# First attention in row pairs: two heads share TensorE's rows, two head groups take turns

### Which function is being tuned?

```python
Q, K, V = (heads(WQ), heads(WK), heads(WV))          # x: (1, 2048, 128), 16 heads of 8
score = jnp.einsum('bhqd,bhkd->bhqk', Q, K) / jnp.sqrt(jnp.asarray(D_K, x.dtype))
score = score + mask                                  # -inf above the diagonal
score = score - jnp.max(score, axis=-1, keepdims=True)
score = jnp.exp(score)
score = score / jnp.sum(score, axis=-1, keepdims=True)
out = jnp.einsum('bhqk,bhkd->bhqd', score, V)
```

### What was edited?

Pieces and scores are laid out for pairs of heads. Even heads take rows 0 to 63 and odd heads rows 64 to 127, with eight of the nine products of parts (8 x 8 = 64 rows). The ninth product and the two rows of the maximum lie in a shared "last place". A piece for one head is now one matmul of 64 rows with the eight products, and the pieces of two heads follow each other. A score of the second kind is two matmuls of 64 rows that add into one bank: the eight products, then the last place. The causal mask of a piece is added by two matmuls of 64 rows instead of one of 128.

The scores have four PSUM banks (one for each head), and pieces, turned maxima and turned outputs share a ring of three. The copies of the maxima rows and of the value sums go from VectorE to ScalarE. The items of two groups now take turns, in an order of their own. The clears cover only the last places, and the first loads go by group and chunk, in more DMAs. Pieces are spread over the units by their width, half of them ahead of a unit's scores and half behind.

```diff
...
-    ROWS = 96
+    RT = 64
+    MAXROW = 32
+    RING = 3
...
-        KS = sb("KS", [P, 2, HG, S], BF16)
-        QS = sb("QS", [P, 2, HG, S], BF16)
+        KS = sb("KS", [P, 2, 4, S], BF16)
+        QS = sb("QS", [P, 2, 4, S], BF16)
...
-        mhl = sb("mhl", [P, CT, HG, 2], BF16)
+        mhl = sb("mhl", [P, CT, P], BF16)
+        mcols = mhl[:, :, MAXROW:RT + MAXROW].rearrange("p t (o r) -> p t o r", o=2)[:, :, :, 0:2 * HG].rearrange(
+            "p t o (h c) -> p t o h c", c=2)
...
+        KPARTS, QPARTS = (0, 1, 2, 0, 1, 2, 0, 1), (0, 1, 2, 1, 2, 0, 2, 0)
+        KLAST, QLAST = 2, 1
...
+        def last_row(j):
+            pr, o = divmod(j, 2)
+            return (RT + 2 * HG if o else 0) + DK * pr
+        def max_row(j):
+            return (RT if j % 2 else MAXROW) + 2 * j
...
+        PART_LOADS = [2 * len(runs_of(KPARTS)) + 2 * len(runs_of(QPARTS)), 2 * HG]
+        def eight_loads(b, first, lo, hi):
+            for k, dst, seq in ((1, KS, KPARTS), (0, QS, QPARTS)):
+                for row, a, n in runs_of(seq):
+                    for o in range(2):
+                        at = RT * o + row
+                        yield (dst[at:at + DK * n, b, 0:2, lo:hi],
+                               qk_dram[k, first + o:first + HG:2, a:a + n, :, lo:hi].rearrange(
+                                   "j a d s -> (a d) j s"))
+        def last_loads(b, first, lo, hi):
+            for j in range(HG):
+                rows = slice(last_row(j), last_row(j) + DK)
+                yield KS[rows, b, 2 + j // 2, lo:hi], qk_dram[1, first + j, KLAST, :, lo:hi]
+                yield QS[rows, b, 2, lo:hi], qk_dram[0, first + j, QLAST, :, lo:hi]
+        def head_loads(w, b, first, lo, hi):
+            return (eight_loads, last_loads)[w](b, first, lo, hi)
...
-        items = [(0, c) for c in range(CH)] + [(g, c) for g in range(1, GROUPS) for c in reversed(range(CH))]
+            return 16 * (HG + sum(PART_LOADS) * (g // 2))
+        items = [(0, 0), (1, 0), (0, 1), (1, 1), (0, 2), (0, 3), (1, 2), (1, 3),
+                 (2, 3), (2, 2), (3, 3), (3, 2), (2, 1), (3, 1), (2, 0), (3, 0)]
...
+        def both(a):
+            return [('piece', 2 * a), ('piece', 2 * a + 1)]
+        ring_order = ([e for a in range(piece_end[0]) for e in both(a)] + [('maxima', 0)]
+                      + [e for u in range(UNITS) for e in [e for a in hosted(u) for e in both(a)] + turns[u]]
+                      + [('output', ITEMS - 1)])
+        ring = {e: i for i, e in enumerate(ring_order)}
+        def ring_bank(e):
+            return HG + ring[e] % RING
...
+            sp.wait_ge(heads_free[0], 1)
+            load_ones(0)
             store_parts(0)
             store_parts(1)
-            sp.wait_ge(heads_free[0], 1)
             sp.wait_ge(qk_stored[0], 16 * 6)
-            load_heads(0, 0, 0, CW, first_loaded[0])
+            load_heads(0, 0, 0, 0, CW, a_rows[0][0])
             store_parts(2)
-            load_ones(0)
             store_parts(3)
             for stored in qk_stored:
                 sp.wait_ge(stored, 16 * 6 * 2)
-            load_heads(0, 0, 2 * CW, S, first_loaded[2])
+            load_heads(0, 0, 0, CW, S, a_rows[0][1])
             sp.wait_ge(heads_free[1], 1)
             load_ones(1)
-            load_heads(1, HG, 0, S, heads_loaded[1])
+            load_heads(1, 1, HG, 0, CW, b_rows[1][0])
+            load_heads(1, 0, 0, CW, S, b_rows[0][1])
+            load_heads(0, 1, HG, CW, S, a_rows[1][1])
+            load_heads(1, 1, HG, CW, S, b_rows[1][1])
...
-            clear(KS, 0)
+            link(clear(KS, 0, 2, 4))
...
+                pattern(ident2[rows, :, :], 0, [[RT, 2], [-1, P]], 1, ALU.not_equal, 1.0)
+                pattern(causal2[rows, :, :], 0, [[RT, 2], [-1, P]], 1, ALU.is_ge, MASKED)
...
-            clear(KS, 1)
-            clear(QS, 1)
-            clear_values(1).then_inc(heads_free[1], 1)
+            link(clear(KS, 1, 2, 4))
+            clear(QS, 1, 2, 3).then_inc(heads_free[1], 1)
             pool.wait_ge(heads_free[1], 1)
+            link(clear_values(1))
...
-            act.wait_ge(qk_stored[1], 16 * 6)
-            for dst, src in head_loads(0, 0, CW, 2 * CW):
-                act.dma_start(dst, src).then_inc(first_loaded[1], 16)
+            act.wait_ge(qk_stored[0], 16 * 6)
+            for dst, src in head_loads(1, 0, 0, 0, CW):
+                act.dma_start(dst, src).then_inc(b_rows[0][0], 16)
+            for dst, src in head_loads(0, 1, HG, 0, CW):
+                act.dma_start(dst, src).then_inc(a_rows[1][0], 16)
+            def maxima_rows(it):
+                g, c = items[it]
+                act.wait_ge(m_turned, it + 1)
+                mps = ps[:, ring_bank(('maxima', it)), :].bitcast(BF16)
+                for o in range(2):
+                    rows = slice((MAXROW, RT)[o], (MAXROW, RT)[o] + 2 * HG)
+                    act.activation(QS[rows, g % 2, 2, CW * c:CW * c + CW], mps[rows, 0:CW], ACT.Copy)\
+                       .then_inc(m_rows, 1)
+            def copy_item(it):
+                act.wait_ge(pv_done, first_unit[it + 1])
+                if it == 0:
+                    for s in qk_stored:
+                        act.wait_ge(s, 16 * 6 * 2)
+                act.activation(oT[:, it % 2, :], ps[:, 7, :], ACT.Copy).then_inc(o_copied, 1)
...
+                if kb == 2 and it > 0:
+                    copy_item(it - 1)
...
+                    act.wait_ge(b_ready[j % 2], n // 2 + 1)
+                    act.activation(pT[:, u % 3, j, off:CW], ps[:, n % HG, off:CW], ACT.Exp, scale=SCALE)\
...
-            def score_piece(a):
-                it, qi, j, kc = pieces[a]
+            def ring_turn(e):
+                if ring[e] >= RING:
+                    what, n = ring_order[ring[e] - RING]
+                    if what == 'piece':
+                        pe.wait_ge(a_maxed, n + 1)
+                    elif what == 'maxima':
+                        pe.wait_ge(m_rows, 2 * n + 2)
+                    else:
+                        pe.wait_ge(o_normed, n + 1)
+                return ring_bank(e)
+            def score_pieces(a):
+                it, qi, pr, kc = pieces[a]
                 g, c = items[it]
-                w = CW if kc < c else P * (qi + 1)
-                if a >= 3:
-                    pe.wait_ge(a_maxed, a - 2)
-                o = ps[:, 3 + a % 3, 0:w]
-                ins = mm(o, QS[0:ROWS, g % 2, j, P * (CT * c + qi):P * (CT * c + qi) + P],
-                         KS[0:ROWS, g % 2, j, CW * kc:CW * kc + w], True, kc < c)
-                if kc == c:
-                    ins = mm(o[:, w - P:w], identb[:, :], causal[:, :], False, True)
-                ins.then_inc(a_ready, 1)
-            def bank6_read(what, it):
-                before = turn_order.index((what, it)) - 1
-                if before >= 0:
-                    last, n = turn_order[before]
-                    pe.wait_ge(m_rows if last == 'maxima' else o_normed, n + 1)
+                w = piece_width(a)
+                if a == first_piece[it]:
+                    if g < 2:
+                        pe.wait_ge(a_rows[g][c > 0], 16 * PART_LOADS[0])
+                    elif it == of_group[g][0]:
+                        pe.wait_ge(heads_loaded[g % 2], heads_there(g))
+                for o in range(2):
+                    rows = slice(RT * o, RT * o + RT)
+                    to = ps[:, ring_turn(('piece', 2 * a + o)), 0:w]
+                    ins = mm(to, QS[rows, g % 2, pr, P * (CT * c + qi):P * (CT * c + qi) + P],
+                             KS[rows, g % 2, pr, CW * kc:CW * kc + w], True, kc < c)
+                    if kc == c:
+                        for r in range(2):
+                            ins = mm(to[:, w - P + RT * r:w], ident2[rows, r, :], causal2[rows, r, RT * r:P],
+                                     False, r == 1)
+                    ins.then_inc(a_ready[o], 1)
...
-            def scores(u, j):
+            def scores(u, pr):
                 it, kb = units[u]
                 g, c = items[it]
                 off = P * max(0, kb - CT * c)
-                n = HG * u + j
-                if n >= 3:
-                    pe.wait_ge(b_exped, n - 2)
-                mm(ps[:, n % 3, off:CW], KS[0:ROWS + 2 * HG, g % 2, j, P * kb:P * kb + P],
-                   QS[0:ROWS + 2 * HG, g % 2, j, CW * c + off:CW * c + CW]).then_inc(b_ready, 1)
-            def values(u, j):
+                if kb == 0 and pr == 0:
+                    if g < 2:
+                        pe.wait_ge(b_rows[g][c > 0], 16 * PART_LOADS[1])
+                        pe.wait_ge(heads_loaded[g], heads_there(g))
+                for w in range(2):
+                    if kb == 0 and pr == 0 and w == 1:
+                        pe.wait_ge(m_rows, 2 * it + 2)
+                    for o in range(2):
+                        j = 2 * pr + o
+                        n = HG * u + j
+                        if w == 0 and n >= HG:
```

(126 more changed lines are left out.)

92 lines of the change are left out of this document (32 added, 60 removed).

### What does the profiler show before the change?

The page is one execution under the profiler, slowest core; times in us unless marked ns, Lnnn a source line. Parts: engine busy times, 40 slices in busy tenths (PEclk is TensorE's granted clock), DMA queues, the critical chain, the costliest instruction groups (busy, mean ns, idle before and its releaser), DMA issues.

```text
span 793.2 us, 15254 instructions
## 1 busy us (share of the span) xinstructions
PE 676.5 (85%) x5976; PEld 307.4 (39%) x5976; DVE 590.4 (74%) x1378; ACT 437.3 (55%) x827; POOL 151.6 (19%) x199
## 2 busy tenths in 40 slices
PE   4579989999999999999999999859778888724990
PEld 2333322333334333343333333425544555512880
DVE  6888999988889999888996765366977688640333
ACT  2502556676766766767767777433246888302430
POOL 7600010101002111010020101220113004452451
PEclk9855999999999999999999999979977999555996
DMA  4678600000520001600000000320000000003006
GB/s 129 163 148 127 164 1 1 1 2 1 92 29 1 1 1 34 88 1 1 2 1 1 1 1 1 117 124 0 1 2 2 2 4 31 18 17 74 24 28 172
DMA packets 31611, 31.86 MB, mean 40 GB/s; under 512 B 4212, under 2 KB 27900, under 8 KB 31284
## 3 DMA queue, kind: packets, MB, share of 16 engines
q1 hardware_dynamic: 29076, 27.76, 15.9%
q0 software_dynamic: 1792, 2.54, 1.1%
q10 hardware_dynamic: 672, 0.59, 0.3%
HBM read 20.64 MB, written 11.12 MB: 40 GB/s over the span
## 4 chain that ended last, share of the span: by engine, by line
PE 65%; DVE 22%; ACT 4%; issue 3%; DMA 2%; POOL 1%; SPq 1%; POOLq 0%; DVEq 0%; ACTq 0%
PE ps L1277 63%; DVE tmax L949 8%; DVE KS L1103 3%; DVE stats L844 2%; POOL slot_in_dram L626 1%; DVE nrm L858 1%; SPq L402 1%; ACT KS L783 1%; DVE QS L967 1%; ACT KS L782 1%; PE ps L1363 1%; ACT pT L705 1%; DVE mv L849 1%; DMA KS<-picked_dram 1%; PE ps L1661 1%
## 5 line engine op out<-in xcount | busy, mean ns | idle before, releaser
L705 ACT ACTIVATE pT<-ps 128x512 f32<-128x512 f32 (+3 forms) x640 | 298.2, 538 | 172.0 <-PE ps L1277 170.1
L949 DVE TENSOR_REDUCE tmax<-ps 128x1 f32<-128x512 f32 (+3 forms) x640 | 349.2, 603 | 54.2 <-PE ps L1277 51.7
L1277 PE MATMUL ps<-KS,QS 96*128 96x512 bf16 (+3 forms) x640 | 227.5, 369 | 17.0 <-DVE tmax L949 8.8
L1277 PE MATMUL ps<-QS,KS 104*128 104x512 bf16 (+3 forms) x640 | 221.2, 353 | 3.4 <-ACT pT L705 1.6
L1277 PE MATMUL ps<-pT,Vg 128*32 128x512 f32 (+3 forms) x1280 | 150.7, 543 | 0.3 <-ACT pT L705 0.2
L1277 PEld LDWEIGHTS ps<-KS,QS 96*128 96x128 bf16 x640 | 63.3, 99 | 167.5 <-DVE tmax L949 131.9
L604 POOL TENSOR_SCALAR_AFFINE_SELECT pT<-pT 128x512 f32<-128x512 f32 x64 | 40.6, 635 | 407.1 <-ACT pT L705 407.1
L1277 PEld LDWEIGHTS ps<-QS,KS 104*128 104x128 bf16 x640 | 62.4, 99 | 71.7 <-ACT pT L705 31.7
L1277 PE MATMUL ps<-causal,identb 128*128 128x128 bf16 x256 | 59.4, 233 | 0.0
L539 POOL TENSOR_TENSOR rstd<-ve,neghalf 128x4 f32<-128x4 f32 x20 | 20.5, 1023 | 134.0 <-DVE ve L853 134.0
L1277 PEld LDWEIGHTS ps<-pT,Vg 128*32 128x32 f32 x1280 | 25.5, 108 | 51.4 <-ACT pT L705 41.3
(11 more groups left out here) (202 smaller groups left out, 659.6 us busy)
## 6 DMA issues: line engine op xcount, KB each, us to landing
QS<-in_L_ffn_w_dram SPq DMA_DIRECT2D x2, 2048.0 KB, 9.8
KS<-qk_parts_dram SPq DMA_DIRECT2D x9, 384.0 KB
qk_parts_dram<-shared SPq DMA_DIRECT2D x24, 128.0 KB, 2.4
picked_dram<-zeros SPq DMA_DIRECT2D x1, 2048.0 KB, 21.9
KS<-picked_dram SPq DMA_DIRECT2D x8, 256.0 KB, 4.5
QS<-qk_parts_dram SPq DMA_DIRECT2D x6, 256.0 KB
slot_in_dram<-zeros SPq DMA_DIRECT2D x1, 1320.0 KB, 16.7
QS<-qk_parts_dram SPq DMA_DIRECT2D x3, 384.0 KB
```

The lines of the kernel that those rows point to most:

```text
L705: act.activation(pT[:, u % 3, j, off:CW], ps[:, n % 3, off:CW], ACT.Exp, scale=SCALE)\
L949: dve.tensor_reduce(tmax[:, it % 2, HG * qi + j, kc:kc + 1], ps[:, 3 + a % 3, 0:w], AX.X, ALU.max).then_inc(a_maxed, 1)
L1277: return pe.matmul(o, lhsT, rhs, start=start, stop=stop, skip_group_check=True)
```

### How fast was the old version?

| what | before |
|---|---|
| time, median of three | 794.5 us |
| lowest and highest | 794.28 to 795.06 us |
| the profiled execution's time, and its span | 794.92 us, 793.2 us |
| TensorE busy | 676.5 us (85%) |
| VectorE busy | 590.4 us (74%) |
| ScalarE busy | 437.3 us (55%) |
| GpSimd busy | 151.6 us (19%) |
| mean granted TensorE clock | 0.91 |

### Did it help?

Run time went down by 0.81%.

The changed kernel takes 787.9 us (median of five, 786.6 to 790.0) against 794.5 us (five runs, 794.0 to 795.1): 6.6 us less, ratio 0.9919 with a 95% interval of 0.9899 to 0.9938. The forecast was 43.5 us less. The time lies inside the forecast's range, and the side is right, but the gain is less than a sixth of the one expected.

What follows compares the result with a forecast made beforehand. TensorE's order was taken to bound the first attention, with VectorE close behind and the bound after the change. From 794.5 us, 48 us less for that attention and 5 us more for DMA issues gave 751 us, range 715 to 800.

Steps and rivals of the forecast that it cites:

- That pairs of 64 rows stream at once: First attention: 64-row pieces of two heads stream together on two array halves; two matmuls per score cost what one did.
- The relief of TensorE: First attention: about half of the pieces' at most 100.8 us goes; TensorE then needs about 2.1 us for a mean unit.
- The bound moves to VectorE: First attention: VectorE, with 375 us of work and busy for 86%, sets about 437 us, 48 us less.
- The length of the stage: First attention runs from about 41 to about 530 us: 160 units in about 485 us, 3.0 us each.
- The cost of loads: More DMA issues ahead of the first pieces, and 24 on ScalarE, cost about 5 us.
- The rival I named: First attention: bf16 pairs don't overlap, scores cost up to 116 us more, pieces save nothing; 830 us; chance of slower 0.15.

### Why was the prediction right in direction and wrong in size?

**The main cause of the measured outcome.** Loads that the new order makes late took most of the gain back, and the gain was small because TensorE's order still bounded the stage. With the loads of head groups 2 and 3 left out, the changed kernel takes 777.5 us, 17 us under before; with them it takes 787.9. So the change earned about 17 us, and the late loads gave 10.5 us back. A steady unit (128 keys for four heads, timed from exponential to exponential) got faster by 2 to 7%. How far TensorE alone allows it shows when each maximum is taken over half of its columns in both kernels, so that VectorE is out of the way: over the 16 units of group 0's chunk 3 the unit then falls from 2.72 to 2.50 us. With whole maxima it went from 2.79 to 2.62 us.

**That pairs of 64 rows stream at once: right.** Eight score matmuls of 64 rows and 512 columns hold the array for 0.86 us, as four of 104 rows did at 0.22 us each. The Trainium skill, "TensorE: Matmul & The Clock Gate", section "Packing small matmuls — row/col tiling", says that matmuls in different row groups of the array run concurrently; the trace agrees with these 0.86 us. The row that the prediction read it from, 128 matmuls of 717 ns that fill 40.6 us, doesn't show it by itself: every matmul's record outlasts the distance to the next (0.38 us and 0.22 us in the kernel before).

**The relief of TensorE: right for a full unit, too large for a mean one.** Half of the pieces' time was to go, 0.43 us of a full unit, and TensorE was then to need 2.1 us for a mean unit. A full unit with four full pieces did fall by 0.42 us, from 2.90 to 2.48, both with the maxima halved. But with the maxima halved the changed kernel still takes about 2.5 us for a mean unit (152 units in 390 us behind the first two items, 13 us of it at the two late loads, by an estimate from undisturbed items of the same length). Pairs can't be parted, so the pieces lie unevenly: a unit that hosts six of them takes 3.33 us there, because TensorE waits for a bank of the ring of three.

**"The bound moves to VectorE": the step that failed.** The stage was to follow from VectorE's work, 375 us at 86% busy, 437 us. Its work fell about as forecast (measured 364 us). But it was busy for 84% already, so 86% was no more than the state of before, and it fell to 80%: the stage takes 458 us. Two runs show that the bound didn't move. With each of VectorE's maxima taken over half of its columns, 134 us of its work gone, the changed kernel's stage still takes 438 us, and its steady units fall by 0.08 to 0.12 us only (2.62 to 2.50, 2.57 to 2.49). With the value matmuls as bf16, which relieves TensorE, the same units fall by 0.20 to 0.22 us and the kernel by 34.3 us. That is less than the 0.65 us by which the values of a full unit get shorter (1.06 to 0.41 us), since VectorE then bounds: both engines are near the pace, TensorE nearer.

**The length of the stage: a term that was mis-sized.** I took about 485 us (41 to about 530 us), 3.0 us a unit. From first maximum to last exponential it is 465 us, and a unit of the steady part takes 2.71 us. The time behind 506 us belongs to the next stage, which the change doesn't touch. This alone is 20 us of gain that wasn't there to be had.

**The cost of loads: in another place, and twice its size.** I allowed 5 us for more DMA issues ahead of the first pieces. I read the new order of items as neutral. It isn't: with two groups in turn, a buffer comes free when the next group is due in 15 us, while 24 issues and the transfers take 20. TensorE waits 4.3 us and then runs at 1.2 GHz, where the value matmuls of a unit take 1.93 us instead of 1.07, until the clock is back; about 75 us later it waits 2.1 us once more, with the same behind it. Together that is the 10.5 us by which the kernel without these loads is faster. Undoing the order alone isn't the cure: the kernel then takes 789.5 us, because the first item that needs the long load comes too early and VectorE stands still for 11.8 us.

So of the 43.5 us forecast, 20 weren't in the stage and 10.5 went at the late loads. The rest, about 6 us, lies with VectorE's share of the stage, which without the late loads is 81% instead of 86%: it loses time from 40 to 120 us (8.4 us less busy than before) and in the last third, where units host few pieces, TensorE bounds, and a unit fell from 2.40 to 2.48 us to 2.35 to 2.38 only.

**The rival I named** (pairs don't overlap, 830 us) is refuted by the same eight matmuls. That more relief of TensorE does pay shows in the values as bf16: 51.5 us less on the kernel before, where VectorE is then busy for 39.8 of 40 us.

What stays open: how the loss from 40 to 120 us divides between the later load, the copies that moved to ScalarE and the clock, and what a fourth bank for the pieces would give; no run took one of them by itself. The clock there isn't the program's alone: without the late loads, which come 150 us later, the mean granted clock from 40 to 80 us was 0.74 instead of 0.50, and the third item began 0.8 us earlier.

### What carries over to other kernels?

Before sizing a gain, work out each engine's own need over a whole item and not over its best unit: here TensorE's fell by 0.42 us in a full unit and by 0.22 over the item, to 2.50 us a unit, while the kernel with VectorE as the bound (values as bf16) runs at 2.42. With two needs so close the kernel ran above both, at 2.62. A share of busy time that one expects afterwards has to be held against the share that the engine has now, over the same stretch. And when work of two buffers is interleaved, ask when each buffer comes free and how long its refill takes: here both came free late, and behind a wait of 4.3 us TensorE ran at half clock for another 5 us or so.

### What did the runs show of the hardware?

- After TensorE had waited 4.28 us, eight value matmuls took 1.93 us and then 1.54 us instead of 1.07; the granted clock was back at 1.00 about 5.3 us after the wait, and in the mean over 250 to 256 us it was 0.57. Behind the wait of 2.12 us, from 326 to 330 us, the mean was 0.61.

```profile
250.00:256.00 6.00, 6.00 (x34) 1.29 (x34) 3.09 (x7) 1.64 (x4) 0.53 (x1) 0.57 0.00 0
...
326.00:330.00 4.00, 3.24 (x16) 0.69 (x18) 2.08 (x6) 0.35 (x1) 0.00 (x0) 0.61 0.00 0
```

- The same instructions can meet another clock: from 40 to 80 us the changed kernel was granted 0.50 in the mean, and 0.74 when it ran without the loads that come at 230 us and later.
- A matmul that reads the upper halves of fp32 numbers as bf16, a stride of four bytes, is hardly slower for it: four of 512 columns on four column strips fill 0.41 us, where one bf16 matmul of 512 columns without a stride lasts 0.38 to 0.39, and where the fp32 ones, eight instructions, fill 1.06.

```profile
255.89 0.41 PE L1369 MATMUL ps<-pT,Vg 128*32 128x512 bf16 x4
```

That line is of the changed kernel with bf16 values, by time.
